# Gates of a mixture of experts: laid out by group of rows and expert

## What was changed

The gates in SBUF and in memory are laid out in three groups of rows (rows 0 to 3, 4 to 6, and 7); within a group they stand by expert and then by block. An expert's gates are then 16, 12 and 4 blocks in one run each: 8 KB, 6 KB and 2 KB, where a run was one block of 512 bytes. Each expert's gates are loaded in three transfers. For expert 0 the first two groups have semaphores of their own, and `weigh` waits in the first four units for the first group alone, in the next three for the second. The order of issue is expert 0's groups 0 and 1, expert 1's groups 0 and 1, and group 2 of both after the last row's store. The last product of the gates on VectorE is written in the new order, one instruction for each group. The store and the transposes take the same number of elements as before.

```diff
+def gate_groups(B):
+    return ((0, 4), (4, B - 1), (B - 1, B))
...
-        cw = keep("cw", [P, B, NT, E])
+        cw = keep("cw", [P, B * NT * E])
...
+        def gates_by_token(first, last):
+
+            return cw[:, first * NT * E:last * NT * E].rearrange("p (e n) -> p n e", e=E)
...
-                w = cw[:, first:last].rearrange("p b j e -> p (b j) e")
+                both = lg[:, first:last].rearrange("p b j s e -> p (b j) s e")
+                w = both[:, :, 0]
...
-                ve.tensor_tensor(w, w, ws.unsqueeze(2).broadcast_to([P, n, E]), ALU.mult).then_inc(cw_ready, 1)
+                for lo, hi in parts:
+                    at, m = (lo - first) * NT, (hi - lo) * NT
+                    ins = ve.tensor_tensor(gates_by_token(lo, hi), w[:, at:at + m],
+                                           ws[:, at:at + m].unsqueeze(2).broadcast_to([P, m, E]), ALU.mult)
+                ins.then_inc(cw_ready, 1)
...
-        def gate_rows(e, rows=slice(0, NTOK // P)):
-
-            return cw_dram[rows, bass.ds(e, 1), :].rearrange("q e p -> e q p").broadcast_to(
-                [P, rows.stop - rows.start, P])
+        def load_gates(sp, e, par, group):
+
+            first, last = gate_groups(B)[group]
+            n = (last - first) * NT
+            rows = cw_dram.rearrange("q e p -> (q e) p")[bass.ds(first * NT * E + e * n, n)]
+            return sp.dma_start(cwb[:, par, first * T:last * T].rearrange("p (q t) -> p q t", t=P),
+                                rows.unsqueeze(0).broadcast_to([P, n, P]))
...
-                    known_rows = NTOK // P - T // P
-                    for rows in (slice(0, known_rows), slice(known_rows, NTOK // P)):
-                        if rows.start > 0:
-                            last_row["sp"]()
-                            sp.wait_ge(cw_stored, 16 * 3)
-                        for k in range(2):
-                            sp.dma_start(cwb[:, k].rearrange("p (q t) -> p q t", t=P)[:, rows],
-                                         gate_rows(k, rows)).then_inc(cw_loaded[k], 16)
+                    for group in range(2):
+                        load_gates(sp, 0, 0, group).then_inc(cw_first[group], 16)
+                    for group in range(2):
+                        load_gates(sp, 1, 1, group).then_inc(cw_loaded[1], 16)
+                    last_row["sp"]()
+                    sp.wait_ge(cw_stored, 16 * 3)
+                    for k in range(2):
+                        load_gates(sp, k, k, 2).then_inc(cw_loaded[k], 16)
                     return
...
-                sp.dma_start(cwb[:, 1 - par].rearrange("p (q t) -> p q t", t=P), gate_rows(e + 1)).then_inc(
-                    cw_loaded[1 - par], 16)
+                for group in range(3):
+                    load_gates(sp, e + 1, 1 - par, group).then_inc(cw_loaded[1 - par], 16)
...
-                first_rows = isinstance(e, int) and e == 0 and isinstance(t, int) and t < NU - 1
-                ve.wait_ge(cw_loaded[par], 16 if first_rows else 8 * (e - par) + 32)
+                if is_first_expert(e) and t < NU - 1:
+                    ve.wait_ge(cw_first[0] if t < gate_groups(B)[0][1] else cw_first[1], 16)
+                else:
+
+                    ve.wait_ge(cw_loaded[par], 24 * (e - par) + (48 if par else 16))
```

More of the change, by code:

```diff
@@ L253, in attention @@
         NEXT = {"XT", "QKV0", "QKV1", "QKV2", "QKV3", "N0", "N1"}
-        GATES = {"CW0": (0, 4), "CW1": (4, B - 1), "CW2": (B - 1, B)}
+        GATES = {f"CW{k}": rows for k, rows in enumerate(gate_groups(B))}
+        def gates_by_token(first, last):
+            return cw[:, first * NT * E:last * NT * E].rearrange("p (e n) -> p n e", e=E)
         ALL = [job for n in range(STEPS) for job in SIDE.get(n, [])]
@@ L447, in side @@
                     mm = pe.transpose(bank[0:(last - first) * NT * E, 0:P],
-                                      cw[:, first:last].rearrange("p b j e -> p (b j e)"), ident[:])
+                                      cw[:, first * NT * E:last * NT * E], ident[:])
                 jobs.filled(mm, job)
@@ L874, in gates_steps @@
                 m = lmax[:, first:last].rearrange("p b j s -> p (b j s)")
-                w = cw[:, first:last].rearrange("p b j e -> p (b j) e")
+                both = lg[:, first:last].rearrange("p b j s e -> p (b j) s e")
+                w = both[:, :, 0]
                 ws = cws[:, first:last].rearrange("p b j -> p (b j)")
-                both = lg[:, first:last].rearrange("p b j s e -> p (b j) s e")
+                parts = [rows for rows in GATES.values() if first <= rows[0] and rows[1] <= last]
                 vec.did(ve.tensor_reduce(m, a, AX_X, ALU.add))
@@ L1081, in experts @@
         cw_loaded = [sem("cw_loaded_even"), sem("cw_loaded_odd")]
+        cw_first = [sem("cw_first_rows"), sem("cw_middle_rows")]
         up_done = sem("up_done")
```

## What the kernel has to compute

```python
x = x + layernorm(attention(layernorm(x)))          # 16 heads of 8
router = softmax(x2 @ w_router)                     # x2 = layernorm of x, [8, 512, 8]
gate_w = softmax((x2 @ w_gating) / 0.1)
g = einsum('bsh,ehf->ebsf', x2, w_gate); u = einsum('bsh,ehf->ebsf', x2, w_up)
expert_out = einsum('ebsf,efh->ebsh', silu(g) * u, w_down)
cw = router * gate_w
cw = cw / (cw.sum(-1, keepdims=True) + 1e-9)
out = einsum('ebsh,bse->bsh', expert_out, cw)
x = x + layernorm(out)
```

## Where the time went without the edit

| | |
|---|---|
| Time, median of 3 runs | 988.57 us (986.52 to 990.60) |
| Profiled execution, its time | 987.57 us |
| its span | 984.2 us |
| TensorE busy | 884.4 us (90%) |
| VectorE busy | 707.4 us (72%) |
| ScalarE busy | 613.5 us (62%) |
| Gate loads of 1,792 KB (2), issue to landing, median | 35.3 us |
| Gate loads of 256 KB (2) | 7.5 us |
| Gate loads of 2,048 KB (6) | 29.2 us |

### One profiled run, no edit

The page is one execution under the profiler, slowest core; times in us unless marked ns, Lnnn a source line. Parts: engine busy times, 40 slices in busy tenths (PEclk is TensorE's granted clock), DMA queues, the critical chain, the costliest instruction groups (busy, mean ns, idle before and its releaser), DMA issues. The chain is left out here.

```text
span 984.2 us, 16545 instructions
## 1 busy us (share of the span) xinstructions
PE 884.4 (90%) x4803; PEld 557.9 (57%) x4803; DVE 707.4 (72%) x1645; ACT 613.5 (62%) x945; POOL 213.5 (22%) x287
## 2 busy tenths in 40 slices
PE   2499998999999998698899999999999999999991
PEld 1224333333333335576677777777777777777760
DVE  7864867768586755597677777777777777777882
ACT  2298888879798895345545555555555555555662
POOL 7233030311303001111111111111111111111665
PEclk9599999999999999899999999999999999999995
DMA  5000000000000002510530330410401502300001
GB/s 165 1 1 1 1 0 0 0 0 0 0 0 0 1 1 51 87 18 1 100 72 1 52 66 0 71 46 10 87 21 23 94 0 36 49 0 1 22 22 43
DMA packets 49105, 28.17 MB, mean 29 GB/s; under 512 B 1328, under 2 KB 47024, under 8 KB 49072
## 3 DMA queue, kind: packets, MB, share of 16 engines
q1 hardware_dynamic: 49072, 27.77, 14.4%
HBM read 25.54 MB, written 2.23 MB: 28 GB/s over the span
## 5 line engine op out<-in xcount | busy, mean ns | idle before, releaser
L1272 ACT ACTIVATE act_g<-gate 128x512 f32<-128x512 f32 x256 | 153.0, 598 | 259.1 <-PE up L1208 258.9
L522 ACT ACTIVATE probs<-scores 128x1024 f32<-128x1024 f32 x256 | 252.4, 1029 | 44.5 <-PE scores L375 42.8
L1340 DVE TENSOR_TENSOR h<-act_g,up 128x512 f32<-128x512 f32 x256 | 175.8, 687 | 138.6 <-ACT act_g L1272 137.9
L1347 DVE TENSOR_TENSOR h_lo<-h,h_hi 128x512 fp32r<-128x512 f32 x256 | 202.4, 791 | 0.0
L1445 POOL TENSOR_TENSOR acc<-acc,term 128x512 f32<-128x512 f32 (+1 forms) x56 | 75.2, 1342 | 435.2 <-DVE term L1361 435.2
L1279 ACT ACTIVATE h_hi<-h 128x512 fp32r<-128x512 f32 x256 | 159.9, 625 | 6.0 <-DVE h L1340 6.0
L389 PE MATMUL pv<-probs,V 128*32 128x512 f32 x1024 | 137.5, 609 | 0.0
L1222 PE MATMUL down<-h_lo,w_hi 128*128 128x512 f32 x256 | 108.5, 424 | 15.8 <-DVE h_lo L1347 14.9
L375 PE MATMUL scores<-QK 64*128 64x512 bf16 x512 | 100.3, 389 | 11.2 <-ACT probs L522 8.7
L375 PEld LDWEIGHTS scores<-QK 64*128 64x128 bf16 x512 | 25.1, 92 | 150.3 <-ACT probs L522 91.0
L1222 PE MATMUL down<-h_hi,w_hi 128*128 128x512 f32 x256 | 102.9, 402 | 2.7 <-ACT h_hi L1279 2.7
(11 more groups left out here) (126 smaller groups left out, 1125.0 us busy)
## 6 DMA issues: line engine op xcount, KB each, us to landing
cwb<-expert_weights SPq DMA_DIRECT2D x6, 2048.0 KB, 29.2
cwb<-expert_weights SPq DMA_DIRECT2D x2, 1792.0 KB, 35.3
x_all<-in_x SPq DMA_DIRECT2D x8, 256.0 KB, 4.2
raw_w<-in_w_gate SPq DMA_DIRECT2D x8, 256.0 KB, 28.3
raw_w<-in_w_up SPq DMA_DIRECT2D x8, 256.0 KB, 11.1
raw_w<-in_w_down SPq DMA_DIRECT2D x8, 256.0 KB, 10.4
out<-res SPq DMA_DIRECT2D x8, 256.0 KB, 2.3
cwb<-expert_weights SPq DMA_DIRECT2D x2, 256.0 KB, 7.5
```

The costliest lines, as they stand in the source:

```text
L522: act.activation(probs[:, n % 2, c * 2 * T:(c + 1) * 2 * T], S[half % 2][:], ACT.Exp, bias=1.0, scale=SCALE).then_inc(probs_ready, 1)
L1272: act.activation(act_g[:, j % 2], G[j % 2][:], ACT.Silu).then_inc(silu_done, 1)
L1340: ve.tensor_tensor(h[:, j], act_g[:, j % 2], U[j % 2][:], ALU.mult).then_inc(h_done, 1)
L1347: ve.tensor_tensor(h_lo[:, j], h[:, j], h_hi[:, j].bitcast(F32), ALU.subtract).then_inc(lo_done, 1)
```

## Expected

Where the change acts, the prediction had VectorE and TensorE taking turns and both standing still for a transfer. Its terms, 8.2 + 2.5 - 0.2 = 10.5 us saved, led to 978 us, range 974.5 to 982.

## On the chip

The edit saved 1.1% of the run time.

| | before | after |
|---|---|---|
| Time, median | 987.82 us (986.52 to 990.60, 4 runs) | 977.24 us (976.29 to 977.99, 4 runs) |
| Ratio | | 0.9889, 95% interval 0.9864 to 0.9913 |
| Span of the profiled execution | 984.2 us | 974.2 us |

The change takes 10.6 us off, 1.1%. Where it comes from is read from the start of each product with the gates (`weigh`). First the timeline of VectorE after the change, units 0, 1, 6, 7 and 8 of the walk and the very last product; the first and the fourth answer to the earlier trace rows.

A forecast was written before the change was run, and what follows sets the result against it.

The forecast's parts named there:

- first stall: Before expert 0's first product with the gates: the waits and slower matmuls after them all go, 6.2 + 2 = 8.2 us.
- second stall: After the last row: waits for its gate loads and expert 2's weights, sharing a queue, nearly vanish, 2.5 us.
- 0.2 us more: Split product of the gates on VectorE: one added instruction costs about 0.2 us.
- The rival: All eight experts: larger bursts disturb engines' memory reads by 2% of 580 us, 11.6 us, giving about 990 us; slower: 0.02.
- the faster loads of the later experts: Gate loads of the later experts: nothing gained, as those experts wait for no gates.

## Review

### Why the prediction was right in its time, and mis-sized in its second term

**The main cause.** The kernel before stood still twice for gate transfers that moved in runs of 512 bytes at about 80 GB/s; the change removed both stalls, and the trace shows no other place where time was won. The time fell from 987.82 to 977.24 us; the lead of the changed kernel is 7.95 us at the second product with the gates, 10.13 us at the ninth, and 10.06 us at the last of the 64. 978 us was forecast, with a range of 974.5 to 982.

**The first stall, forecast at 8.2 us: 7.95 us.** VectorE waited 6.80 us for the first expert's load of 1.8 MB, TensorE behind it for 6.24 us, and TensorE's clock was at 1.2 GHz for some ten matmuls after that, spaced by 0.43 us instead of 0.23. All of it went; the changed kernel came to this product 0.23 us later (396.33 against 396.10), so the stall itself was worth 8.2 us. The prediction gave as reasons that the first four rows would land in time even at the old rate, and that long runs would be faster besides. Each of the two alone suffices: with the wait split and the runs left at 512 bytes the kernel took 979.86 us (from 987.44 on that chip) and its first product waited for nothing (the 1 MB it needs landed 15.9 us after its issue, where 13 was forecast, and 2.3 us early); with long runs and the first product made to wait for all 3.6 MB of the early loads, it took 975.06 us and waited for nothing either. The rate came out higher than the prediction's "177 to 233 GB/s seen for weights": about 400 GB/s, with the loads in by 389 us where 396 was needed. So in this kernel the long runs carry the gain, and the split of the wait is a second remedy for the same stall.

**The second stall, forecast at 2.5 us: a net 2.1 us here, by the wrong sum.** A unit is one row of 512 tokens for one expert; unit 7 is the last row for the first expert, unit 8 the next expert's first. Between the products of units 6 and 8 the time fell from 23.17 to 21.07 us. What the prediction had right is the mechanism: the last row's gates and, behind them in the queue, expert 2's weights arrive sooner. From the issue of the first of these gate loads the weights landed after 10.2 to 10.5 us in the three traces with the last row in runs of 512 bytes, and after 6.7 to 7.3 us in the three with 2 KB. With only the last row's gates in runs of 2 KB, the kernel took 984.36 us, 3.1 us less than before; with only those gates put back to 512 bytes, the changed kernel took 980.99 us, and ScalarE waited 2.1 us for the weights again. What it had mis-sized is the term. The waits were worth about 3 us: with long runs and the wait for all early loads the clock held, and the stretch took 20.05 us, 3.1 less than before (with 2 KB for the last row alone, where the clock held too but the loads were issued about 1 us late, it took 21.44). In the profiled execution of the changed kernel TensorE fell to 1.2 GHz for eight or nine matmuls behind unit 6, and the stretch took 21.07 us, so about 1.0 us was given back. The prediction had no term for that, so this part of its sum came out near by two errors that offset each other, which is luck.

**The costs.** The product of the gates in two instructions takes 0.54 us instead of 0.39, close to the 0.2 us more that was forecast. The rival, that larger bursts would slow the engines of all eight experts, did not happen: the lead is 10.13 us at unit 8 and 10.06 us 475 us later, with loads of 1 MB at some 400 GB/s in between, and VectorE's product and difference of a chunk take 687 and 791 ns on average in both kernels. As forecast, the faster loads of the later experts (2 MB in 29.2 us before; parts of 1 MB, 768 KB and 256 KB in 4.7, 6.0 and 7.0 us after) brought nothing, as no product waited for them.

**What stays open.** Why the clock fell behind unit 6 in three profiled executions (the changed kernel, and the two with 512-byte gates for the last row but no first stall) and not in the three others (the kernel before, the one with 2 KB for the last row alone, and the one with long runs and a wait for all early loads), after idle stretches of the same 2.6 us, was not settled; nor whether it falls in every execution of a kernel, as each has one profile. With the last row's gates back at 512 bytes the runs spread from 977.78 to 983.66 us, and the one profile, of the fastest, does not show why.

### What to carry to other kernels

Where an engine waits for a load, look at the run length of its access pattern as well as at its size: a layout in which the reader's slice is contiguous made this load five times as fast, and what stood behind it in the same queue came sooner too. Waiting only for the part that is needed first cured the same stall without any new layout, so the two are alternatives to be tried apart before both are kept. A gain in transfers counts only where a wait ends on them: the loads of experts 2 to 7 became several times faster and brought nothing.

### What the runs showed of the hardware that was not expected

The rate of these spread loads by run length: about 80 GB/s at 512 bytes, about 400 GB/s at 6 to 8 KB. From 380 to 388 us the 16 DMA engines were busy for 40% of the time at 80 GB/s before the change, and for all of it at 411 GB/s after, so with short runs it was not they that were full; what held the rate was not tested. The issue took longer too: SyncE spent 15.24 us on two loads of 1.8 MB in short runs, 28.28 us on the same bytes in four, and 1.88 us on those four in long runs; it had nothing else to issue until 457 us or later.

The granted clock after an idle stretch of TensorE of about 2.6 us: 1.2 GHz for eight or nine matmuls in three of six profiled executions, 2.4 GHz throughout in the other three, at the same place in the program.
